# The second attention of a two-layer gated block: biases as a fifth matmul row, queries scaled and tokens normalised by GpSimd

## The chip, the cores and the metric

One NeuronCore of one Trainium2 chip runs the whole program. The metric is the device time of one execution in microseconds (us). Five engines work beside each other and meet only at semaphores: TensorE (PE in the rows, PEld for its weight loads), VectorE (DVE), ScalarE (ACT), GpSimd (POOL), and SyncE (SP), which here only issues transfers.

## The reference, cut to what matters

```
x = x + tanh(g_xattn[0]) * L0_xattn(layernorm(x), ctx, ...)
x = x + tanh(g_ffn[0])   * L0_ffn(layernorm(x), ...)
x = x + tanh(g_xattn[1]) * L1_xattn(layernorm(x), ctx, ...)      # the stage of this change
x = x + tanh(g_ffn[1])   * L1_ffn(layernorm(x), ...)

# L1_xattn: 800 tokens (8*100), 512 channels, 16 heads of 32, 2888 keys (8*361) for every token
q = (x @ Wq + bq) / sqrt(32)         # per head and token: step = max|q|/127, q = round(q/step)*step
k, v = split(cond @ Wkv + bkv)       # quantised in the same way (k by row, v by channel)
attn = softmax(q @ k.T)              # per row: step = max/255, rounded to 0..255 steps
out = (attn @ v) @ Wp + bp
```

## The kernel before

The program runs its stages one after the other: the first attention, the first feed-forward layer, a stage that makes keys and values of the context, the second attention (`layer1_attention`, the stage of the change), and a mixture of experts.

The second attention takes the 800 tokens in seven tiles: tiles 0 to 5 of 128 tokens, tile 6 of 32. A **unit** `u` is one head of one tile, 16 units to a tile; the last tile packs four heads to a unit, so there are 100 units. A unit's 2888 keys are cut into three pieces `s` of 1024, 1024 and 840. The softmax needs the row's maximum first, so the scores are made twice: `scores_max(u+1, s)` for the next unit, which VectorE reduces in `maximum`, and `scores_exp(u, s)` for this one, which ScalarE turns into integers from 0 to 255 in `exps`. GpSimd copies the integers to bf16, SyncE's queue transposes them by DMA (two transfers a unit), and TensorE multiplies them with the values three units later (`values`). The three score buffers `pS0` to `pS2` go round between the two kinds of scores, so that each of TensorE, VectorE and ScalarE waits on the other two within one unit: `scores_exp(u, 1)` waits until VectorE has reduced piece 0 of unit u+1, `scores_exp(u, 2)` until it has reduced piece 1, and `scores_exp(u+1, 0)` until it has reduced piece 2; `scores_max(u+1, 2)` waits for ScalarE's piece 0 of unit u, and so on.

The work that happens once per tile is put into certain units by the table `extra(u)`; I call the loop's pass over unit 16t+i **slot i** of tile t. All of it goes through one PSUM buffer `pX`, in the order of a list; `x_full` and `x_free` count its uses. In slot 2 TensorE turns the normalised tokens of the next tile (`x`); in slot 3 it turns the finished output of the tile before (`o`), and in slots 5 to 7 it projects it by `wp` in three column parts `y0` to `y2` of 192, 160 and 160 columns; in slots 8 to 10 it projects the next tile's queries by `wq` in the same three parts `q0` to `q2`; in slots 12 and 15 it turns the rounded queries (`q3a`, `q3b`). A projection is four fp32 matmuls, one for each 128 channels, two behind piece 1 and two behind piece 2. ScalarE copies `x`, `o`, `q3a` and `q3b` out of `pX` one slot later, between its pieces 0 and 1.

VectorE has the rest of this work. It normalises the next tile in slot 0 between pieces 1 and 2. One slot after each projection, between pieces 0 and 1, it takes the product out of `pX`: `add_O` adds the bias and then the gated sum to `X`, `take_q` adds the bias and reduces each head's absolute maximum. In slot 11 it makes the steps (`steps_q`, through the helper `fake_quant_steps`), and in slot 12 it scales and rounds the queries (`quantise_q`). In slot 2 `finish` divides the tile before by its sums. The weights `wq` and `wp` and the two biases, broadcast to 128 partitions, are loaded at the head of the stage.

## Time and profile before

| | |
|---|---|
| median of 3 runs | 1875.52 us (1875.43 to 1878.38) |
| profiled execution | 1880.28 us, of which the span from first to last instruction is 1878.5 us |
| the second attention, first weight load to last unit's bias | from 1084.97 to 1597.49 us of the span |
| tiles 0 to 5, between the first biases of their units | 72.81, 81.03, 78.82, 79.54, 78.20 and 77.37 us |
| busy share of the whole span | TensorE 86%, VectorE 59%, ScalarE 45%, GpSimd 18% |

The shares are means over stages with different limits; in this stage the engines' busy times have to be read slot by slot. A slot is measured here from the start of one unit's `d_nm` instruction on VectorE (the last thing it does for a unit) to the next one.

### The profile page before, as it was taken

What the parts mean: (1) busy time and instruction counts of PE and PEld (TensorE: products, weight loads), DVE (VectorE), ACT (ScalarE), POOL (GpSimd) and SP (SyncE); (2) the same over time, 40 slices, a digit from 0 to 9 for tenths busy, and PEclk for the clock granted to TensorE, in tenths of its full rate; (3) what the DMA queues carried; (4) which work ended last, traced back from release to release, by engine and by line L of the source; (5) the groups of instructions that cost most, each with busy time, mean ns of one, the idle gap of its engine ahead of it and who ended that gap; (6) DMA issues with size and microseconds to landing.
All of it is one profiled execution on the core that took longest, in us unless ns stands there. A gap on an engine that the chain in (4) does not pass through costs nothing. (4 is left out here: it accounts for less than half of the span.)

```text
span 1878.5 us, 26198 instructions
## 1 busy us (share of the span) xinstructions
PE 1615.0 (86%) x9011; PEld 912.6 (49%) x9011; DVE 1110.0 (59%) x2176; ACT 846.7 (45%) x1521; POOL 345.4 (18%) x374
## 2 busy tenths in 40 slices
PE   5899999999999998588999458888888888699993
PEld 1555555555555554475555224444343443547772
DVE  4564645455464544544777858888888888231112
ACT  1433443434343434440444328868778787212210
POOL 0000000000000000000000016656556566020013
PEclk9899999999999999799999759989899999789997
DMA  9100000000000000500110069989899899688974
GB/s 298 41 1 20 0 20 0 20 0 20 0 20 4 16 5 0 218 1 23 34 34 26 1 229 173 162 144 160 144 162 151 147 164 151 152 275 288 337 246 131
DMA packets 350957, 188.74 MB, mean 100 GB/s; under 512 B 306242, under 2 KB 312302, under 8 KB 350862
## 3 DMA queue, kind: packets, MB, share of 16 engines
q1 hardware_dynamic: 346574, 173.60, 39.7%
q0 software_dynamic: 4288, 13.90, 2.1%
q8 instruction: 56, 0.92, 0.2%
q14 instruction: 39, 0.32, 0.1%
HBM read 90.86 MB, written 21.23 MB: 60 GB/s over the span
## 5 line engine op out<-in xcount | busy, mean ns | idle before, releaser
L1140 PE MATMUL d_pS<-K3T,d_Q3T 96*128 96x512 bf16 (+1 forms) x1152 | 320.7, 390 | 73.1 <-DVE d_mx L1334 54.2
L1283 ACT ACTIVATE d_E<-d_pS,d_nm,d_qstep 128x1024 int16<-128x1024 f32 (+1 forms) x288 | 331.4, 1151 | 97.7 <-PE d_pS L1140 84.2
L1334 DVE TENSOR_REDUCE d_mx<-d_pS 128x1 f32<-128x1024 f32 (+1 forms) x300 | 340.5, 1155 | 36.9 <-PE d_pS L1140 30.6
L1246 POOL CAST d_I<-d_E 128x1024 bf16<-128x1024 int16 (+1 forms) x300 | 297.1, 999 | 220.1 <-ACT d_E L1283 173.8
L1140 PEld LDWEIGHTS d_pS<-K3T,d_Q3T 96*128 96x128 bf16 x1152 | 85.2, 100 | 233.6 <-DVE d_mx L1334 141.7
L351 ACT ACTIVATE a_P<-a_pS,a_nm,a_qscale 100x461 f32<-100x461 f32 x128 | 94.2, 736 | 229.4 <-DVE a_nm L458 229.3
L831 POOL MEMSET identb<- 128x128 bf16 x1 | 0.2, 204 | 855.9 <-POOLq L546 855.9
L456 DVE TENSOR_REDUCE a_mx<-a_pS 100x1 f32<-100x461 f32 x128 | 81.2, 634 | 102.8 <-PE a_pS L255 99.4
L223 PE MATMUL a_pR<-a_wq,a_xnT 128*100 128x512 f32 x256 | 121.4, 619 | 6.7 <-DVE a_qr L409 5.9
L254 PE MATMUL a_pS<-a_kT,a_qT 128*100 128x461 f32 x256 | 120.7, 553 | 4.6 <-ACT a_kT L347 2.6
L283 PE MATMUL a_pY<-a_wo,a_aT 128*100 128x512 f32 x256 | 115.8, 595 | 5.3 <-DVE a_aT L477 5.3
L273 PE MATMUL a_pV<-a_PTs,a_v 128*128 128x400 f32 (+2 forms) x256 | 95.2, 515 | 12.6 <-ACT a_PTs L362 12.4
L1829 DVE COPY e_y<-e_pO 128x512 f32<-128x512 f32 x28 | 19.4, 692 | 144.5 <-PE e_pO L1654 144.5
L1183 PEld LDWEIGHTS d_pV<-scratch,d_IT 128*128 128x128 bf16 (+1 forms) x2300 | 77.0, 98 | 29.6 <-issue 7.3
L865 PE MATMUL c_pK<-scratch 128*128 128x512 f32 (+1 forms) x184 | 83.9, 599 | 3.5 <-POOL identb L833 1.8
L865 PE MATMUL c_pV<-scratch 128*128 128x512 f32 (+1 forms) x184 | 82.7, 592 | 0.0
L211 PE MATMUL a_pR<-a_wkc,a_ctx 128*128 128x512 f32 (+1 forms) x288 | 73.8, 407 | 9.3 <-DVE a_wkc L396 9.3
L1642 PE MATMUL e_pH<-e_xsT,e_w 128*128 128x128 f32 (+1 forms) x672 | 80.4, 277 | 0.0
L1183 PE MATMUL d_pV<-scratch,d_IT 128*128 128x32 bf16 (+2 forms) x2300 | 78.2, 181 | 2.5 <-DMA d_IT<-d_I 2.5
L1642 PEld LDWEIGHTS e_pH<-e_xsT,e_w 128*128 128x128 f32 (+1 forms) x672 | 77.4, 185 | 0.6 <-issue 0.5
L263 PEld LDWEIGHTS a_pT<-ident,a_P 100*128 100x128 f32 (+2 forms) x512 | 51.1, 147 | 53.0 <-issue 35.8
L1654 PE MATMUL e_pO<-e_w,e_hT 128*128 128x512 f32 x168 | 76.6, 593 | 0.0
(298 smaller groups left out, 2441.3 us busy)
## 6 DMA issues: line engine op xcount, KB each, us to landing
e_w<-in_w SPq DMA_DIRECT2D x28, 704.0 KB, 7.3
e_w<-in_w SPq DMA_DIRECT2D x28, 512.0 KB, 8.4
xslot<-d_zero SPq DMA_DIRECT2D x28, 256.0 KB, 7.9
e_got<-xslot SPq DMA_DIRECT2D x28, 256.0 KB, 4.7
yslot<-e_y POOLq DMA_DIRECT2D x28, 256.0 KB, 6.9
a_kr<-in_ctxT SPq DMA_DIRECT2D x8, 722.0 KB, 4.0
scratch<-in_ctxF SPq DMA_DIRECT2D x11, 512.0 KB, 3.8
e_w<-in_w SPq DMA_DIRECT2D x28, 192.0 KB, 9.6
```

The lines of the kernel that those rows point to most:

```text
L223: mm = nc.tensor.matmul(out[0:n, :], lhs[c], rhs[c], start=(c == 0), stop=(c == KC - 1))
L254: nc.tensor.matmul(pS[h % 2][0:T, 0:KEYS0], qT[:, h, :], kT[:, h // REP, :], start=True, stop=False)
L273: mm = nc.tensor.matmul(pV[:, 0:REP * T], v_sb[0:n, c, g * HD:(g + 1) * HD], PTs[0:n, g % 2, c, :], start=(c == 0), stop=(c == 3))
L283: mm = nc.tensor.matmul(pY[0:T, :], aT[:, h, :], wo_sb[:, h, :], start=(h == 0), stop=(h == HQ - 1))
L351: nc.scalar.activation(P[:, i % 3, :], pS[i % 2][0:T, 0:KEYS0], ACT.Exp, bias=nm[:, i:i + 1], scale=qscale[:, i:i + 1], accum_out=den[:, i ...
L865: mm = nc.tensor.matmul(out[0:n, :], ctx_sb[i][:, d, 128 * c:128 * c + n], wkv[:, d, half * D:(half + 1) * D], start=(d == 0), stop=(d == ...
L1140: mm = nc.tensor.matmul(out[:, a:a + n], Q3T[:, i, :], K3T[:, i, key + a:key + a + n], start=True, stop=True)
L1183: mm = nc.tensor.matmul(out, IT[0:n, u % NIT, ch, :], rhs, start=(ch == 0), stop=(ch == NK - 1))
L1246: nc.gpsimd.tensor_copy(I[:, u % 2, key:key + keys], E[:, u % 2, key:key + keys]).then_inc(rounded, 1)
L1283: nc.scalar.activation(E[:, u % 2, key:key + keys], pE[s][:, 0:keys], ACT.Exp, bias=nm[:, u % 2:u % 2 + 1], scale=qpack[:, i:i + 1] if pac ...
L1334: nc.vector.tensor_reduce(mx[:, first + s:first + s + 1], pM[s][:, 0:PIECE[s][1]], AX, ALU.max)\
L1642: mm = nc.tensor.matmul(pH[k % 2][0:EROWS[m], 128 * m:128 * (m + 1)], w1_sb[b][:, c, m * 128:m * 128 + EROWS[m]], xsT[k % 2][:, c, :], sta ...
```

## The change

The biases are no longer broadcast and added by VectorE: they are loaded to one partition, and each projection gets a fifth matmul that multiplies a row of ones with the row of biases. The queries are copied out of `pX` by ScalarE (one slot after each product, between its pieces 0 and 1). VectorE reduces the 16 heads' maxima in one instruction in slot 11, now between pieces 1 and 2, and makes the steps there with scalar_tensor_tensor instructions that have a tensor of ones or of 1e-8 as second operand, in place of tensor_scalar. GpSimd multiplies the queries by the inverse steps behind its first piece of slot 12, and VectorE rounds them in slot 13 between pieces 0 and 1. GpSimd also normalises the tokens, behind its first piece of slot 0. `add_O` is one instruction that reads `pX` itself. The first half of the turned queries moves from slot 12 to slot 13, and for the last tile all 16 heads are turned and copied at once.

```diff
-        bq_sb, bp_sb = sb("bq", [128, D]), sb("bp", [128, D])
+        bq_sb, bp_sb, one = sb("bq", [1, D]), sb("bp", [1, D]), sb("one", [1, 128])
+        ones, tiny = sb("ones", [128, H1]), sb("tiny", [128, H1])
...
-            after = {2: "x", 8: "q0", 9: "q1", 10: "q2", 12: "q3a", 13 if t + 1 == LAST else 15: "q3b"}
+            after = {2: "x", 8: "q0", 9: "q1", 10: "q2", 13: "q3a"}
+            if t + 1 < LAST:
+                after[15] = "q3b"
...
-            sp.dma_start(bq_sb[:], bq.partition_broadcast(128)).then_inc(bias_in, 16)
-            sp.dma_start(bp_sb[:], bp.partition_broadcast(128)).then_inc(bias_in, 16)
+            sp.dma_start(bq_sb[:], bq.partition_broadcast(1)).then_inc(bias_in, 16)
+            sp.dma_start(bp_sb[:], bp.partition_broadcast(1)).then_inc(bias_in, 16)
...
-            def project(part, lhs, w, r, chunks):
+            def project(part, lhs, w, bias_row, r, chunks):
                 a, b = COLS[part]
                 for c in chunks:
-                    mm = nc.tensor.matmul(pX[0:r, 0:b - a], lhs[:, c, 0:r], w[:, c, a:b], start=(c == 0), stop=(c == KC - 1))
+                    nc.tensor.matmul(pX[0:r, 0:b - a], lhs[:, c, 0:r], w[:, c, a:b], start=(c == 0), stop=False)
                 if KC - 1 in chunks:
-                    mm.then_inc(x_full, 1)
+                    nc.tensor.matmul(pX[0:r, 0:b - a], one[:, 0:r], bias_row[:, a:b], start=False, stop=True).then_inc(x_full, 1)
...
         @block.gpsimd
         def _(pool):
+            def normalise(t):
+                r = rows(t)
+                nc.gpsimd.tensor_scalar(xn[0:r, :], X[0:r, t, :], mv[0:r, t, 0:1], rstd[0:r, t, :], ALU.subtract, ALU.mult)\
+                    .then_inc(xn_ready, 1)
+
+            def scale_q(t):
+
+                r = rows(t)
+                heads = lambda t_: t_[0:r, :].rearrange("p (h d) -> p h d", d=D1)
+                pool.wait_ge(qnew_ready, t + 1)
+                nc.gpsimd.tensor_tensor(heads(qb), heads(qb), qinv[0:r, :].unsqueeze(2).to_broadcast([r, H1, D1]), ALU.mult)\
+                    .then_inc(qm_ready, 1)
...
+                    t, i, packed = spot(u)
+                    if not packed and s == 0 and i == 0:
+                        normalise(t + 1)
+                    if not packed and s == 0 and i == 12:
+                        scale_q(t + 1)
...
+                if name in ("q0", "q1", "q2"):
+                    a, b = COLS[int(name[1])]
+                    nc.scalar.copy(qb[0:r, a:b], pX[0:r, 0:b - a]).then_inc(x_free, 1)
+                    if name == "q2":
+                        act.drain()
+                        act.sem_inc(qb_ready, 1)
...
-            def take_q(t, part):
+                step, inv, more = qstep[0:r, t % 2, :], qinv[0:r, :], ones[0:r, :]
+                dve.wait_ge(qb_ready, t + 1)
+                nc.vector.tensor_reduce(amax[0:r, :], heads(qb, r), AX, ALU.max, apply_absolute_value=True)
+                dve.drain()
+                nc.vector.scalar_tensor_tensor(step, amax[0:r, :], SCALE / 127.0, tiny[0:r, :], ALU.mult, ALU.max)
+                dve.drain()
+                nc.vector.reciprocal(inv, step)
+                nc.vector.scalar_tensor_tensor(nqstep[0:r, t % 2, :], step, -1.0, more, ALU.mult, ALU.mult)
+                dve.drain()
+                nc.vector.scalar_tensor_tensor(inv, inv, SCALE, more, ALU.mult, ALU.mult).then_inc(qnew_ready, 1)
...
-                nc.vector.tensor_tensor(y[0:r, a:b], pX[0:r, 0:b - a], bp_sb[0:r, a:b], ALU.add).then_inc(x_free, 1)
-                dve.drain()
-                nc.vector.scalar_tensor_tensor(X[0:r, t, a:b], y[0:r, a:b], gate[0:r, 1:2], X[0:r, t, a:b], ALU.mult, ALU.add)
+                nc.vector.scalar_tensor_tensor(X[0:r, t, a:b], pX[0:r, 0:b - a], gate[0:r, 1:2], X[0:r, t, a:b],
+                                               ALU.mult, ALU.add).then_inc(x_free, 1)
```

VectorE, slots 11 and 12 of tile 0, before. `d_mx` rows are the maxima of the score pieces, `d_top` and `d_nm` end a unit, `d_qb` holds the queries of the next tile:

```order
L1334 TENSOR_REDUCE d_mx<-d_pS 128x1
L1310 TENSOR_TENSOR d_qb<-d_pX,d_bq 128x160
L1313 TENSOR_REDUCE d_amax<-d_qb 128x5
L748 TENSOR_SCALAR d_qstep<-d_amax 128x16
L750 RECIPROCAL d_qinv<-d_qstep 128x16
L753 TENSOR_SCALAR d_qinv<-d_qinv 128x16
L1320 TENSOR_SCALAR d_nqstep<-d_qstep 128x16
L1334 TENSOR_REDUCE d_mx<-d_pS 128x1 x2
L1341 TENSOR_REDUCE d_top<-d_mx 128x1
L1346 TENSOR_SCALAR d_nm<-d_top,d_nqstep 128x1
L1334 TENSOR_REDUCE d_mx<-d_pS 128x1
L1326 TENSOR_TENSOR d_qb<-d_qb,d_qinv 128x512
```

Everything that makes the steps stands here between the maxima of pieces 0 and 1, and the scaling follows at the same place of the next slot.

VectorE, slot 11 of tile 0, in the changed kernel:

```order
L1360 TENSOR_REDUCE d_mx<-d_pS 128x1 x2
L1341 TENSOR_REDUCE d_amax<-d_qb 128x16
L1343 SCALAR_TENSOR_TENSOR d_qstep<-d_amax,d_tiny 128x16
L1345 RECIPROCAL d_qinv<-d_qstep 128x16
L1346 SCALAR_TENSOR_TENSOR d_nqstep<-d_qstep,d_ones 128x16
L1348 SCALAR_TENSOR_TENSOR d_qinv<-d_qinv,d_ones 128x16
L1360 TENSOR_REDUCE d_mx<-d_pS 128x1
L1367 TENSOR_REDUCE d_top<-d_mx 128x1
```

The steps now stand one piece later, behind one reduction of all heads; the scaling (L1326 before) has left VectorE.

TensorE, slots 9 and 10 of tile 0 in the changed kernel. `d_pS` rows are scores, `d_pV` the values, and `d_one` is the row of ones:

```order
L1106 MATMUL d_pX<-d_wq,d_xnT 128x160 x2
L1108 MATMUL d_pX<-d_bq,d_one 128x160
L1146 MATMUL d_pS<-K3T,d_Q3T 128x512 x4
L1189 MATMUL d_pV<-scratch,d_IT 128x32 x23
L1146 MATMUL d_pS<-K3T,d_Q3T 128x512 x4
L1106 MATMUL d_pX<-d_wq,d_xnT 128x160 x2
L1146 MATMUL d_pS<-K3T,d_Q3T 128x512
```

Before, the same place had no row of L1108; each of the six projections of a tile gains one. All else of TensorE stands as it did, but for the turned queries of slot 12, which stand in slot 13.

## Rows read from the trace of the kernel before

**Rows 1.** Stretches, tile 4: length, busy per engine (count), clock, DMA share, GB/s
```profile
1428.15:1506.35 78.20, 64.64 (x633) 33.59 (x632) 69.80 (x104) 61.89 (x101) 47.24 (x49) 0.98 0.93 155
```

**Rows 2.** Stretches of tile 2: slots 5-10; 11; 12; 13; 14; 15
```profile
1293.32:1322.07 28.75, 26.77 (x260) 16.72 (x259) 25.94 (x42) 22.67 (x37) 18.55 (x19) 1.00 1.03 167
1322.07:1329.68 7.61, 3.94 (x37) 1.66 (x36) 6.45 (x12) 3.38 (x7) 3.08 (x4) 0.76 1.03 154
1329.68:1335.51 5.83, 5.09 (x45) 2.54 (x44) 5.24 (x7) 4.08 (x7) 3.14 (x3) 0.72 0.38 72
1335.51:1339.68 4.17, 3.17 (x34) 1.21 (x32) 3.76 (x5) 3.81 (x6) 2.13 (x3) 1.00 0.73 137
1339.68:1344.55 4.87, 4.07 (x38) 1.72 (x39) 3.76 (x5) 4.44 (x9) 3.55 (x4) 1.00 0.73 135
1344.55:1348.61 4.06, 3.73 (x44) 1.90 (x43) 3.67 (x6) 3.74 (x7) 1.72 (x3) 1.00 1.18 153
```

**Rows 3.** Stretches: tile 4, 0-1; tile 0, 8-10 and 11; tile 1, 14-15; tile 5, 11
```profile
1428.15:1437.18 9.03, 7.12 (x71) 2.79 (x70) 8.40 (x11) 8.14 (x14) 6.57 (x8) 1.00 0.92 174
1150.66:1164.14 13.48, 12.87 (x130) 8.31 (x128) 12.17 (x19) 11.20 (x19) 8.54 (x10) 1.00 1.09 172
1164.14:1170.03 5.89, 3.93 (x37) 1.60 (x36) 5.09 (x11) 3.59 (x7) 3.73 (x5) 0.92 1.12 161
1257.67:1269.79 12.12, 11.69 (x81) 4.97 (x82) 7.70 (x10) 8.10 (x15) 6.37 (x7) 0.58 0.77 143
1558.88:1565.13 6.25, 3.99 (x38) 1.60 (x37) 5.39 (x11) 3.57 (x7) 2.98 (x3) 0.99 1.00 136
```

**Rows 4.** Timeline, slot 11 of tile 2: start, length, instruction [idle before <-releaser]
```profile
1324.35 1.04 POOL L1246 CAST d_I<-d_E 128x1024 bf16<-128x1024 int16 x1 [0.77 <-ACT d_E L1283]
1324.36 1.06 DVE L748 TENSOR_SCALAR d_qstep<-d_amax 128x16 f32<-128x16 f32 x1
1325.75 1.04 POOL L1246 CAST d_I<-d_E 128x1024 bf16<-128x1024 int16 x1 [0.36 <-ACT d_E L1283]
1326.17 0.65 DVE L753 TENSOR_SCALAR d_qinv<-d_qinv 128x16 f32<-128x16 f32 x1
1326.90 0.17 DVE L1320 TENSOR_SCALAR d_nqstep<-d_qstep 128x16 f32<-128x16 f32 x1
1328.47 2.16 PE L1140 MATMUL d_pS<-K3T,d_Q3T 96*128 96x512 bf16 x5 [3.67 <-DVE d_mx L1334]
```

**Rows 5.** Timeline, slot 12 of tile 1: the scaling beside a cast
```profile
1248.63 0.89 POOL L1246 CAST d_I<-d_E 128x840 bf16<-128x840 int16 x1 [3.51 <-ACT d_E L1283]
...
1249.27 0.79 DVE L1326 TENSOR_TENSOR d_qb<-d_qb,d_qinv 128x512 f32<-128x512 f32 x1
```

**Rows 6.** Groups by line, tiles 0 to 5: count, busy us, mean ns, idle before
```profile
L1246 POOL CAST d_I<-d_E 128x1024 bf16<-128x1024 int16 x191 | 200.4, 1055 | 176.0 <-ACT d_E L1283 135.2 <-DMA d_IT<-d_I 40.2
...
L1376 DVE SCALAR_TENSOR_TENSOR X<-d_y,gate,X 128x160 f32<-128x160 f32 x10 | 3.8, 384 | 1.3 <-issue 0.4
...
L1326 DVE TENSOR_TENSOR d_qb<-d_qb,d_qinv 128x512 f32<-128x512 f32 x5 | 3.6, 717 | 0.0
...
L1262 ACT COPY d_OT<-d_pX 128x512 f32<-128x512 f32 x5 | 2.9, 574 | 0.0
...
L1354 DVE RECIPROCAL d_rden<-d_dsum 128x16 f32<-128x16 f32 x5 | 1.3, 253 | 0.4
```

**Rows 7.** Timeline: a half projection of 192 columns, one of 160 (tile 2)
```profile
1295.56 0.82 PE L1101 MATMUL d_pX<-d_wp,d_OT 128*128 128x192 f32 x4
...
1299.97 0.71 PE L1101 MATMUL d_pX<-d_wp,d_OT 128*128 128x160 f32 x4
```

**Rows 8.** Timeline, head of the stage
```profile
1095.46 2.93 PE L1101 MATMUL d_pX<-d_wq,d_xnT 128*128 128x192 f32 x8 [7.97 <-DMA d_wp<-in_Wp]
...
1104.38 0.32 DVE L1310 TENSOR_TENSOR d_qb<-d_pX,d_bq 128x160 f32<-128x160 f32 x1 [2.19 <-PE d_pX L1101]
...
1107.08 0.96 DVE L1328 TENSOR_SCALAR d_q<-d_qb 128x1536 bf16<-128x1536 f32 x1
```

More of the change, by code:

```diff
@@ L1108, in project_q @@
                     pe.wait_ge(xnT_ready, t + 1)
-                project(part, xnT, wq, rows(t), chunks)
+                project(part, xnT, wq, bq_sb, rows(t), chunks)
             def project_O(t, part, chunks=range(KC)):
@@ L1114, in project_O @@
                     pe.wait_ge(OT_ready, t + 1)
-                project(part, OT, wp, rows(t), chunks)
+                project(part, OT, wp, bp_sb, rows(t), chunks)
             def turn_q(t, j):
@@ L1121, in turn_q @@
                 out = pX[:].bitcast(BF16)
-                for h in range(8):
+                for h in range(8 if t < LAST else H1):
                     mm = nc.tensor.transpose(out[0:96, h * r:(h + 1) * r],
@@ L1210, in _ @@
             pe.wait_ge(w_in, 32)
+            pe.wait_ge(bias_in, 32)
+            pe.wait_ge(one_ready, 1)
             for part in range(3):
@@ L1234, in _ @@
         def _(pool):
+            def normalise(t):
[8 more added lines that the diff above has]
+                    .then_inc(qm_ready, 1)
+            normalise(0)
+            nc.gpsimd.memset(one[:], 1.0).then_inc(one_ready, 1)
             nc.gpsimd.memset(zero[:], 0.0).then_inc(zero_ready, 1)
@@ L1250, in copy_extra @@
             def copy_extra(use):
-                if use is None or use[0] not in ("x", "o", "q3a", "q3b"):
+                if use is None or use[0] in ("y0", "y1", "y2"):
                     return
@@ L1399, in _ @@
             mm.then_inc(wp_ready, 1)
-            dve.wait_ge(bias_in, 32)
-            for part in range(3):
-                take_q(0, part)
             steps_q(0)
-            quantise_q(0)
+            round_q(0)
             for s in range(PARTS):
@@ L1413, in _ @@
                 take_extra(before)
-                if before == ("q2", t + 1):
-                    steps_q(t + 1)
-                if not packed and i == 12:
-                    quantise_q(t + 1)
+                if not packed and i == 13:
+                    round_q(t + 1)
                 if u + 1 < NU:
                     maximum(u + 1, 1)
-                if i == 0 and not packed:
-                    normalise(t + 1)
+                if i == 11 and not packed:
+                    steps_q(t + 1)
                 if i == 2 and t:
```

45 lines of the change are left out of this document (15 added, 30 removed).

## The prediction

> **What bounds the kernel now.** I began with the page's busy shares; over the span they say only that TensorE leads, and they mix stages. The stage of the change had to be read by itself. In tile 4 [rows 1] VectorE is busy 69.8 of 78.2 us, TensorE 64.6 and ScalarE 61.9: three engines between 79% and 89%, tied to each other by three score buffers. So I cut tile 2 into slots [rows 2]; a slot is one unit, and the stretches run from one unit's last VectorE instruction to the next one's.
>
> A slot with nothing extra takes 4.06 us (slot 15). Three kinds of slots are longer. (a) Slots 5 to 10, with projections: 28.75 us for six, in which TensorE is busy 26.77, VectorE 25.94. Here it is TensorE that has almost no room. (b) Slot 11: 7.61 us, VectorE busy 6.45, TensorE only 3.94, and its longest wait, 3.67 us, ends at VectorE's maximum [rows 4]. The timeline tells why: a tensor_scalar of 16 elements takes 1.06 us, ending just behind the GpSimd cast that started 0.01 us ahead of it, and the next takes 0.65 us beside the next cast; the third, with no cast beside it, takes 0.17. Tile 0 has this slot in 5.89 us [rows 3]; tiles 1, 3 and 4 take as long as tile 2. (c) Slots with a ScalarE copy of turned queries: slot 13 takes 4.17 us and slot 14, which holds nothing of its own, 4.87 [rows 2]: the copy comes due one slot later. Slots 0 and 1 together, with such a copy and also 1.06 us of normalising on VectorE, take 9.03 us [rows 3], the same as 13 and 14 together (9.04). So the normalising there is hidden behind the copy.
>
> TensorE's granted clock is 0.72 in slot 12 [rows 2], behind the long wait of slot 11: part of the slot ran at 1.2 GHz, the rest at 2.4. What that costs where VectorE is not late anyway is seen in slots 14 and 15 of tile 1: 12.12 us at a mean clock of 0.58, against 8.93 at full clock, so 3.2 us more [rows 3].
>
> **Part 1: the fifth matmul.** Half a projection of 192 columns takes 0.82 us and one of 160 takes 0.71 [rows 7]; each is two channel chunks, so a chunk is 0.41 or 0.355 us. I take the bias row at a chunk's price, as the same columns pass, though it contracts over one partition; no row shows so thin a product, so its bounds are 0 and that. The Trainium skill (TensorE: Matmul & The Clock Gate, "Why this matters for your kernels") says that a matmul over 32 rows takes as long as one over 128; no run here shows it. Per tile: two parts of 192 and four of 160, 2*0.41 + 4*0.355 = 2.24 us. TensorE then has 26.77 + 2.24 = 29.0 us of work in slots that took 28.75.
>
> **Part 2: what VectorE loses in slots 5 to 10.** Six tensor_tensors of some 0.32 us (L1310 in [rows 8]) and three partial maxima. That removes waits of TensorE, of which there are 1.98 us in these slots. But the queries now leave through ScalarE: by the 574 ns for 512 columns [rows 6] a copy of 160 to 192 is between 0.2 (in proportion) and 0.57; I take 0.3. It is issued only behind the exponential of piece 0, and the next half projection waits for it; I allow 0.25 us in each of slots 9 and 10. I take a third of the present idle time as staying: 29.0 + 0.65 = 29.65, **+0.9 us per tile**. Bounds: +0.26 (no idle left) and +2.2 (all of it stays).
>
> **Part 3: slot 11.** New on VectorE between pieces 1 and 2: one maximum over 512, 0.69 us (a pass of 512 elements, as L1326 without a wait, below), three scalar_tensor_tensors of 16 elements, taken at 0.2 (between the 0.17 of a tensor_scalar [rows 4] and the 384 ns of one of 160 [rows 6]), the reciprocal 0.25 [rows 6]: 1.54 us. Before, the slot of tile 0 held 1.4 us of such work and took 5.89; so 6.0 without port waits. Do the new forms wait for casts? They have two operands in SBUF. One row bears on it: L1326, a tensor_tensor with both inputs in SBUF, took 0.79 us with the last 0.25 us of a cast beside it [rows 5], where the mean of its five runs is 717 ns [rows 6], so that the other four average 0.70. So this kind can wait too, and the tensor form removes nothing by itself. The Trainium skill (SBUF — State Buffer, "Who interferes with whom") has the same as a rule: a VectorE instruction with two SBUF inputs contends with a GpSimd instruction that reads SBUF, as one in a 2-port mode does. By that rule the three instructions are as exposed as the three they replace, and what helps is only where the casts fall. In tile 2 the casts stand at 1324.35 and 1325.75; the new chain would reach its first small instruction near 1325.7 and its second near 1326.3. I take 0.35 us of waits: slot 11 = 6.35, **-1.25** in tiles 1 to 4, +0.45 in tile 0, +0.1 in tile 5 (6.25 now [rows 3]). Bounds: 6.0 and, with both waits as long as the two before (1.06 - 0.17 and 0.65 - 0.17 [rows 4]), 7.4.
>
> **Part 4: slots 12 and 13.** They take 5.83 + 4.17 = 10.0 us. Slot 12 loses 0.70 + 0.96 us of VectorE and goes to 4.06, plus the slow clock behind slot 11's wait. A wait of about 1.9 us remains there (1.54 plus gaps and port), and tile 0 shows a clock of 0.92 in slot 11 with such a wait [rows 3]. 3.4 us at half clock cost a third of the 3.2 us above, 1.05; I count half, 0.5. Slot 13 gets the rounding: 4.06 + 0.96 + 0.1 for gaps, and 0.15 for a cast in its way. Sum 4.56 + 5.27 = 9.8, -0.2. GpSimd's scaling: a cast is 1.03 ns per element [rows 6], so 512 elements are 0.53 us with one input and 1.06 with two; bounds 0.5 and 2.1, I take 1.1. It must fit before slot 13's rounding, some 2.3 us behind the cast that precedes it, so it is hidden; it pushes the casts of pieces 1 and 2 back by 0.7 us, which ScalarE does not feel for two units. Without that cover it costs its excess over 2.3 us. The Trainium skill (GPSIMD Engine Reference, 3.1) gives 4497 ns for 2048 elements of such an add; scaled that is an estimate of 1.1 us.
>
> **Part 5: slots 14 to 1.** Turned queries leave in slots 14 and 0. By the pattern of 13 and 14, slots 14 and 15 take 9.04 (now 8.93), slots 0 and 1 9.04 (now 9.03): +0.1. The normalising is worth nothing. In tile 5 one copy instead of two saves some 0.6.
>
> **Part 6: head and tail.** The head waits 7.97 us for the weights [rows 8]. Two broadcasts of 256 KB fall away, some 1.3 to 2.4 us of transfer; I take 1.8. Three bias rows at the head's slow pace (2.93 us for four chunks of 192, so 0.73, and 0.61 for each of 160) add 2.0. From the end of L1310 at 1104.4 to the rounding at 1107.08 + 0.96 were 3.65 us; now copy 0.27, maximum 0.69, steps 0.85, GpSimd 1.1, rounding 0.96 and seven handovers of 0.1 make 4.55: +0.9. Head: +1.1. Tail: the last tile's three bias rows stand bare, one more for tile 5, less one tensor_tensor: +1.0.
>
> **The sum.** Tile 0: slots 8 to 10 +0.85 (TensorE 12.87 busy of 13.48 [rows 3], 1.12 added), slot 11 +0.45, rest +0.1: +1.4. Tiles 1 to 4: +0.9 - 1.25 - 0.2 + 0.1 = -0.45 each, -1.8. Tile 5: +0.9 + 0.1 - 0.6 = +0.4. Head and tail +2.1. Total **+2.1 us**. The profiled execution took 1880.28 us and would take 1882.4; its 4.8 us over the median of 1875.52 belong to the execution, so the forecast for the median is **1877.6 us**. A measurement of this kernel can tell some 0.2% (3.75 us), so this is no change.
>
> **Rivals.** *Faster: TensorE fills its gaps.* If slots 5 to 10 sit at TensorE's 29.0 (+0.25), slot 11 at 6.0 (-1.6), slot 12 at 4.06 with the clock held (-1.8) and slot 13 at 5.0 (+0.85), a tile gains 2.3 us; five tiles, -11.5, with +2.1 for the ends: 1866. For it speaks that VectorE sheds some 5 us of 69.8 per tile; against it that three engines stand within 8 us of each other. Chance 0.30. *Slower: the casts meet the small instructions and the rounding.* The place is VectorE in slots 11 and 13. Slot 11 at 7.4 (+1.05 on my figure) and a whole cast, 0.9 us, ahead of the rounding (+0.75, more likely since GpSimd's scaling pushes the casts of slot 12 toward it): 1.8 us per tile over the forecast, 10.8 over six: 1888. It decides once the two exceed my 0.5 us of waits by 0.3 us per tile. Speaking for it: the same collision happens in slot 11 of tile 2 now [rows 4]. Chance 0.27. *The GpSimd multiply takes over 2.3 us*, and the rounding waits for it, too: 1895, chance 0.03. The forecast with its own range of 1872 to 1884 has 0.40.
>
> **Numbers.** Range 1865 to 1888: the faster rival in, most of the slower. Faster by over 0.2% 0.33 (its rival and a little of the forecast), within 0.2% 0.31, slower 0.36 (its rivals and the upper third of the forecast).
>
> **What would show it.** TensorE's busy time of slots 5 to 10 near 29.0 and their length near 29.65; L1108 at 0.35 to 0.41 us per row; slot 11 near 6.35 with VectorE's small instructions at 0.2 us except where a cast runs; slot 12 near 4.1 to 5; slots 14 and 15 at 9.0; GpSimd's multiply near 1.1 us. I am wrong if a bias row is far cheaper than a chunk, if the aftermath of the copies goes with VectorE's load, or if the small instructions wait for whole casts.

## The result, and the profile after

The changed kernel takes 1900.95 us (median of 4 runs, 1896.65 to 1904.16) beside 1875.97 for the kernel before on the same chip: a ratio of 1.0129, 95% interval 1.0107 to 1.0151. Forecast were 1877.6 us and a range up to 1888. The change makes the kernel slower by some 1.3%, and the forecast is wrong. The size is less sure than the interval says: in four later comparisons the kernel before had medians from 1878.3 to 1882.9 us, beside which 1900.95 is 1.0 to 1.2% slower, and the two profiled executions differ by 1.1%.

The profiled execution has a span of 1898.7 us, 20.2 more than before. From the first transfer of the stage (1084.97 before, 1082.46 after) to the first bias of VectorE, the head, it takes 36.6 us in place of 31.0; the loop over tiles 0 to 5 takes 485.1 in place of 467.8. The last tile and the tail of the stage take 0.4 us more and the mixture of experts 0.7 less, so that everything behind the loop is 0.3 shorter, and the stages ahead, which the change does not touch, were 2.5 shorter in this execution. So +5.6 us are at the head (forecast +1.1) and +17.4 in the loop (forecast 0).

The stretches of tile 2, the view of [rows 2], now with slots 0 and 1 of tile 3 behind them. Columns: length; busy time of PE, PEld, DVE, ACT and POOL, each with its count; PEclk; DMA share; GB/s:

```profile
1300.49:1330.47 29.98, 29.71 (x271) 18.12 (x270) 24.45 (x36) 23.42 (x39) 18.60 (x19) 1.00 0.96 159
1330.47:1337.74 7.27, 4.33 (x38) 1.56 (x38) 6.33 (x10) 4.01 (x9) 3.85 (x4) 0.92 0.73 143
1337.74:1342.93 5.19, 5.14 (x35) 1.99 (x34) 3.76 (x6) 3.19 (x5) 2.69 (x3) 0.50 0.57 109
1342.93:1348.49 5.56, 5.55 (x45) 2.68 (x44) 4.72 (x6) 3.74 (x7) 2.86 (x4) 0.65 0.71 139
1348.49:1352.52 4.03, 3.02 (x34) 1.11 (x31) 3.67 (x6) 3.68 (x6) 2.42 (x3) 1.00 0.62 117
1352.52:1358.43 5.91, 5.53 (x46) 2.80 (x47) 3.85 (x6) 4.56 (x9) 3.60 (x4) 0.71 0.86 165
1358.43:1362.35 3.92, 2.91 (x33) 1.11 (x31) 3.66 (x5) 3.57 (x6) 3.27 (x4) 1.00 0.71 136
1362.35:1368.08 5.73, 5.38 (x37) 2.11 (x38) 3.86 (x6) 4.46 (x9) 4.57 (x5) 0.64 0.80 140
```

In slots 5 to 10 (first line) TensorE is busy 29.71 of 29.98 us: it is the bound, with 2.94 us more work than in [rows 2] where the bias rows were priced at 2.24. From slot 12 on the clock column speaks: 0.50 in slot 12, 0.65 in slot 13, 0.71 in slot 15 and 0.64 in slot 1 of tile 3. Before, slots 11 and 12 of this tile had 0.76 and 0.72 [rows 2], slots 13 to 15 had 1.00, and slots 0 and 1 of tile 3 had 0.97 and 0.69.

Slot 11 of tile 2, from its timeline, to set beside [rows 4]:

```profile
1334.35 0.18 DVE L1343 SCALAR_TENSOR_TENSOR d_qstep<-d_amax,d_tiny 128x16 f32<-128x16 f32 x1
1334.53 1.92 POOL L1270 CAST d_I<-d_E 128x1024 bf16<-128x1024 int16 x2 [0.54 <-ACT d_E L1318]
...
1334.77 0.82 DVE L1346 SCALAR_TENSOR_TENSOR d_nqstep<-d_qstep,d_ones 128x16 f32<-128x16 f32 x1
...
1335.67 0.81 DVE L1348 SCALAR_TENSOR_TENSOR d_qinv<-d_qinv,d_ones 128x16 f32<-128x16 f32 x1
...
1337.48 1.04 PE L1146 MATMUL d_pS<-K3T,d_Q3T 96*128 96x512 bf16 x2 [2.35 <-DVE d_mx L1360]
```

Two casts stand back to back, and each of the two last step operations lasts until one of them ends: 0.82 and 0.81 us for what took 0.18 ahead of them.

The head of the stage in the timeline. GpSimd's first instruction, the normalising, starts 9.15 us behind the stage's first transfer; it has nothing ahead of it, and the wait is put down to issue. The projection starts at 13.3 us, though the weights were there by 7.9 us (VectorE's first work on `wp`, which waits for them, starts then), against 10.5 us before [rows 8]:

```profile
1082.46 0.38 SPq L1066 DMA_DIRECT2D d_wq<-in_Wq  x1
1091.61 2.09 POOL L1245 TENSOR_SCALAR d_xn<-X,mv,rstd 128x512 f32<-128x512 f32 x1 [35.56 <-issue]
...
1095.80 2.90 PE L1106 MATMUL d_pX<-d_wq,d_xnT 128*128 128x192 f32 x8 [0.87 <-ACTq L1293]
```

### The profile page after: what moved, and what is told of

Its sections match the earlier page's. It is cut to its first block and busy times, and to the rows that moved or that the text cites. A ratio compares the mean times of both kernels' runs of the same rounds, so it can differ in the third digit from the quotient of the medians.

```text
span 1898.7 us, 26277 instructions
## 1 busy us (share of the span) xinstructions
PE 1650.2 (87%) x9095; PEld 924.9 (49%) x9095; DVE 1090.2 (57%) x2108; ACT 849.6 (45%) x1541; POOL 364.6 (19%) x389
## 5 line engine op out<-in xcount | busy, mean ns | idle before, releaser
L1146 PE MATMUL d_pS<-K3T,d_Q3T 96*128 96x512 bf16 (+1 forms) x1152 | 332.3, 409 | 55.2 <-DVE d_mx L1360 35.7
```

The costliest lines, as they stand in the source:

```text
L1146: mm = nc.tensor.matmul(out[:, a:a + n], Q3T[:, i, :], K3T[:, i, key + a:key + a + n], start=True, stop=True)
```

## The experiments

All numbers of slots are means over tiles 1 to 4, in us, each slot measured from one unit's bias instruction to the next as in the prediction; "half" is the time in the loop at the lower clock level of 1.2 GHz, added up from the clock records. The loop is that of the one profiled execution; kernels alike in the loop but for the form of three small operations (the changed one and the third experiment) differ there by 0.1 us. "Stage" is the whole second attention, from its first transfer to the first instruction of the stage behind it. "Ratio" is against the kernel before, run in turn on the same chip.

The ratio holds more than the edits. The stages ahead of this one are the same code in all these kernels, and took from 1079.0 us (e5) to 1085.5 (e15) in the profiled executions. Like kernels have ratios of 1.0129 (changed), 1.0093 (e3) and 1.0128 (e13). So a difference of 0.4% between two ratios is not put down to an edit here; the times inside the stage are what the readings rest on.

| kernel | ratio | 95% | head | loop | stage | half | 0+1 | 5-11 | 12+13 | 14+15 |
|---|---|---|---|---|---|---|---|---|---|---|
| before | 1 | | 31.0 | 467.8 | 542.2 | 51 | 9.57 | 36.53 | 9.89 | 9.72 |
| changed | 1.0129 | 1.0107-1.0151 | 36.6 | 485.1 | 565.6 | 98 | 10.00 | 37.26 | 10.55 | 10.20 |
| e1 vector norm | 1.0090 | 1.0067-1.0113 | 31.9 | 486.0 | 561.6 | 99 | 10.06 | 37.26 | 10.37 | 10.21 |
| e2 no rows | 1.0000 | 0.9980-1.0020 | 32.6 | 467.8 | 544.6 | 88 | 9.89 | 34.34 | 9.83 | 10.46 |
| e3 constants | 1.0093 | 1.0064-1.0122 | 37.2 | 485.1 | 566.2 | 95 | 10.17 | 37.24 | 10.48 | 10.29 |
| e4 fill 11 | 1.0051 | 1.0036-1.0066 | 37.2 | 474.0 | 555.2 | 34 | 9.94 | 37.26 | 8.96 | 9.51 |
| e5 rows K=128 | 1.0019 | 1.0000-1.0037 | 35.9 | 473.9 | 552.0 | 81 | 9.89 | 35.67 | 10.25 | 9.44 |
| e6 rows bf16 | 1.0025 | 0.9996-1.0053 | 35.1 | 473.8 | 552.1 | 78 | 9.93 | 35.64 | 9.82 | 10.00 |
| e7 PSUM steps | 1.0064 | 1.0039-1.0090 | 37.3 | 474.2 | 556.6 | 77 | 10.07 | 36.05 | 9.83 | 9.60 |
| e8 fill 0, 11 | 1.0053 | 1.0030-1.0076 | 37.1 | 471.4 | 550.9 | 30 | 9.07 | 37.26 | 8.96 | 9.71 |
| e9 before + rows | 1.0086 | 1.0069-1.0104 | 31.5 | 485.8 | 562.7 | 82 | 9.58 | 37.97 | 10.82 | 9.65 |
| e10 before + PSUM | 0.9996 | 0.9981-1.0011 | 30.5 | 466.6 | 541.6 | 51 | 9.14 | 34.81 | 12.79 | 8.11 |
| e11 three mends | 0.9940 | 0.9924-0.9957 | 30.5 | 466.4 | 537.7 | 79 | 9.97 | 34.45 | 9.93 | 10.51 |
| e12 and fill 0 | 0.9931 | 0.9912-0.9951 | 30.5 | 457.4 | 528.7 | 51 | 9.02 | 34.46 | 9.66 | 9.61 |
| e13 rows K=64 | 1.0128 | 1.0087-1.0169 | 35.7 | 486.3 | 566.0 | 96 | 10.23 | 37.27 | 10.26 | 10.34 |
| e14 rows first | 1.0137 | 1.0093-1.0180 | 34.5 | 490.2 | 568.6 | 113 | 10.12 | 37.51 | 10.54 | 10.21 |
| e15 adds | 0.9966 | 0.9945-0.9988 | 31.4 | 464.3 | 538.9 | 85 | 9.95 | 34.13 | 9.76 | 10.23 |
| e16 vector norm | 0.9977 | 0.9954-1.0000 | 31.1 | 467.8 | 539.6 | 85 | 10.16 | 34.47 | 9.84 | 10.25 |

**e1: the normalising back on VectorE.**

```diff
-                nc.gpsimd.tensor_scalar(xn[0:r, :], X[0:r, t, :], mv[0:r, t, 0:1], rstd[0:r, t, :], ALU.subtract, ALU.mult)\
+                nc.vector.tensor_scalar(xn[0:r, :], X[0:r, t, :], mv[0:r, t, 0:1], rstd[0:r, t, :], ALU.subtract, ALU.mult)\
...
-                    if not packed and s == 0 and i == 0:
-                        normalise(t + 1)
+                if i == 0 and not packed:
+                    normalise(t + 1)
```

> The changed kernel with the normalising alone moved back to VectorE: at the head ahead of the steps, in the loop in slot 0 between the second and third piece's maxima. Theory GpSimd (its 2.08 us multiply-add in slot 0 keeps the rounding copies, and so the casts and slot 1, late; its late first instruction keeps the head late): slot 1 falls from 5.95 to about 4.8, slot 0 rises from 4.1 to about 4.9, first maxima to head about 2.5 us sooner, together 1890 us against 1901. Theory rows (the bias rows are what slows it): only the head gains, 1898. Theory clock (what counts is half-clock time after a TensorE wait): gain follows whether the half-clock stretch that starts in slot 15 and 1 goes, 1890 if it does, 1898 if not.

The head falls from 36.6 to 31.9 us, and the loop stays (486.0). GpSimd's late start and its 2.09 us were 4.7 us of the head; in the loop the 2.07 us that it takes for a normalising cost nothing, against my first theory. The whole stage is 4.0 us shorter; the medians (1899.8 us, and 1900.8 for e3) are too close to show it. In all ten kernels that begin the stage on GpSimd with this instruction it starts 9.1 to 11.0 us behind the first transfer. The late start does not belong to the engine: a memset stands there now and starts with the stage. Nor does it come wherever this instruction is the first of its kind in the stage: in e11 that one stands in slot 0 of tile 0, and starts as the cast ahead of it ends (1115.24 us, the cast 1114.20 and 1.04 long). What GpSimd does in those 9 us is not shown.

```profile
1082.70 0.19 POOL L1251 MEMSET d_one<- 1x128 f32 x1 [26.42 <-POOLq L784]
```

**e2: no bias rows.** Leaves the biases out of both projections.

```diff
...
-                    nc.tensor.matmul(pX[0:r, 0:b - a], one[:, 0:r], bias_row[:, a:b], start=False, stop=True).then_inc(x_full, 1)
+                    mm.then_inc(x_full, 1)
```

> The changed kernel without the fifth product of each projection: the biases are left out of the computation. My prediction priced them at 2.24 us a tile, some 13.5 us in all; slots 5 to 10 grew by 1.2 us against the kernel before. Theory rows: slots 5 to 10 of tile 2 fall from 29.98 to about 28.5, 1890 us. Theory clock alone: the rows are hidden by VectorE there and the long half-clock stretches stay, 1899 us.

The loop falls by 17.4 us to 467.8, that of the kernel before, and the ratio to 1.000. That the two loops are equal is chance: tiles 1 to 4 together are 4.5 us shorter than before, and tile 0 is 4.2 longer. The loop holds 33 rows, since tile 0 has no output of a tile before it to project. Slots 5 to 11, in which six rows lie, fall from 37.26 to 34.34: 0.49 us for each row. Of these 2.92 us, 2.36 lie in slots 5 to 10 and 0.57 in slot 11. Its half-clock time, 88 us, is hardly below the changed kernel's 98, so this gain is TensorE's own work. The head gains 4.0 us. The rows' own time there was 2.8 (1.00 + 0.90 + 0.90), and the clock gives 2.0 more: the two projections of 160 columns take 1.60 and 1.35 us, and 2.50 each in the changed kernel. GpSimd started 0.7 us later in this execution, which takes part of it back.

**e3: steps with constants in place of tensors.**

```diff
-                nc.vector.scalar_tensor_tensor(step, amax[0:r, :], SCALE / 127.0, tiny[0:r, :], ALU.mult, ALU.max)
+                nc.vector.tensor_scalar(step, amax[0:r, :], SCALE / 127.0, 1e-8, ALU.mult, ALU.max)
...
```

> The changed kernel with the three small step operations back from tensor form to tensor-with-constant form, at the same place in slot 11. Theory port (both forms on fp32 in SBUF wait for the casts that hold the shared port): no change, 1900 us within 3, slot 11 within 0.3 of 7.27. Theory form (the tensor form with two SBUF inputs is what waits): slot 11 falls to about 5.9, the half-clock stretch behind it with it, 1888 us. Before had the constant form and slot 11 of 7.6 us, which speaks for the first.

Nothing moves: slot 11 is 7.27, the loop 485.1. The two last step operations take 0.83 and 0.81 us in both forms, so both meet the casts in the same way, and the tensor form neither helps nor hurts.

**e4: idle products at the end of slot 11.**

```diff
+    FILL = {11: 9}
...
+                for _ in range(FILL[i]):
+                    nc.tensor.matmul(pX[:], Q3T[:, i, :], K3T[:, i, 0:512], start=True, stop=True)
```

> The changed kernel with nine extra bf16 products of 512 columns into the idle bank at the end of slot 11 of tiles 0 to 4, some 1.9 us of work that nothing reads, in the place where TensorE now waits 2.35 us. Theory clock: the 10.2 us at half clock behind slot 11 of each of these tiles go, slots 12 and 13 fall from 10.75 to about 9.0, 1893 us. Theory waits (VectorE and GpSimd set those slots, the clock is a bystander): no change or slower by up to 3 us.

Nine products more in each of tiles 0 to 4, 0.215 us apart, and the loop is 11.2 us shorter. Half-clock time falls from 98 to 34 us; slots 12+13 from 10.55 to 8.96. TensorE's wait in slot 11 costs nothing by itself (the slot still takes 7.28); it is paid for in the slots behind it. The loop by itself, of the changed kernel and of this one, PEclk third from the end:

```profile
1119.05:1604.19 485.14, 428.46 (x3789) 209.88 (x3791) 396.03 (x558) 371.65 (x616) 299.92 (x299) 0.90 0.82 148
```

```profile
1120.57:1594.54 473.97, 416.32 (x3834) 206.55 (x3836) 397.27 (x557) 372.38 (x616) 300.50 (x299) 0.96 0.86 152
```

**e5: the row over 128 partitions.**

```diff
-        bq_sb, bp_sb, one = sb("bq", [1, D]), sb("bp", [1, D]), sb("one", [1, 128])
+        bq_sb, bp_sb, one = sb("bq", [128, D]), sb("bp", [128, D]), sb("one", [128, 128])
...
-            nc.gpsimd.memset(one[:], 1.0).then_inc(one_ready, 1)
+            nc.gpsimd.memset(one[:], 1.0 / 128.0).then_inc(one_ready, 1)
```

> The changed kernel with the bias product over all 128 partitions instead of one: a weight of 1/128 everywhere against the bias broadcast over the partitions. Leaving the rows out gave 20 us back, 0.56 us for each of 36, while a product over 128 partitions adds 0.35 (160 columns) or 0.41 (192). Theory narrow (a product over one partition among products over 128 costs extra, its weights not loading beneath its neighbour): slots 6, 7 and 10 fall by about 0.2 each, the loop by about 7 us, 1893 us. Theory passes (only columns count): no change in the loop, 1900 us, and the head about 0.5 us longer for the larger transfer.

The loop falls by 11.2 us. Filling the partitions more than halves the price: slots 5 to 11 hold six rows at (35.67 - 34.34)/6 = 0.22 us. Timelines show the same at one row. In the changed kernel, the row and the score product behind it:

```profile
1232.29 0.71 PE L1106 MATMUL d_pX<-d_wp,d_OT 128*128 128x160 f32 x4
1232.93 0.53 PE L1108 MATMUL d_pX<-d_bp,d_one 1*128 1x160 f32 x2
1233.40 1.04 PE L1146 MATMUL d_pS<-K3T,d_Q3T 96*128 96x512 bf16 x4
```

and with 128 partitions:

```profile
1237.72 0.71 PE L1106 MATMUL d_pX<-d_wq,d_xnT 128*128 128x160 f32 x4
1238.27 0.43 PE L1108 MATMUL d_pX<-d_bq,d_one 128*128 128x160 f32 x2
1238.54 1.03 PE L1146 MATMUL d_pS<-K3T,d_Q3T 96*128 96x512 bf16 x4
```

From half projection to score product it is 1.11 us over one partition and 0.82 over 128: the narrow row starts 0.09 later, and what stands behind it starts another 0.20 later. This is no single case. At full clock, from the first product of a half projection to the score product behind it, the medians over the loop are (160 columns; 192 columns):

| behind the half projection | 160 | 192 | the row by itself |
|---|---|---|---|
| no row (e2) | 0.55 | 0.65 | |
| a row over 1 partition (changed) | 1.10 | 1.26 | 0.55; 0.61 |
| over 64 (e13) | 1.11 | 1.27 | 0.56; 0.62 |
| over 128 (e5) | 0.82 | 0.98 | 0.27; 0.33 |
| over 1, bf16 (e6) | 0.81 | 0.93 | 0.26; 0.28 |

Half a projection is two chunks in 0.55 or 0.65 us, so a chunk takes 0.27 or 0.33: a row over 128 partitions costs a chunk, and a row over one partition costs two. The slots grow a little less than this (0.49 and 0.22 us a row); TensorE is not the bound at every place in them.

**e6: the row in bf16**, one partition as in the change, biases rounded to bf16 by GpSimd at the head.

```diff
-                project(part, xnT, wq, bq_sb, rows(t), chunks)
+                project(part, xnT, wq, bq_b, rows(t), chunks)
...
+            nc.gpsimd.tensor_copy(bq_b[:], bq_sb[:])
```

> The changed kernel with the bias rows and their ones in bf16 (the biases rounded to bf16): one instruction per row instead of the two of fp32. Theory passes (fp32 is what makes a row dear): the row costs a quarter to a half of 0.56 us, slots 6, 7 and 10 fall by 0.3 or more each, the loop by 11 to 15 us, 1887 us. Theory switch (each row is dear through its place, waiting for the products ahead to drain, whatever its type): no more than 0.1 per slot, 1897 us.

As good as e5 (loop 473.8). An fp32 row is two instructions in the trace, a bf16 row one:

```profile
1240.17 0.71 PE L1107 MATMUL d_pX<-d_wq,d_xnT 128*128 128x160 f32 x4
1240.81 0.24 PE L1109 MATMUL d_pX<-d_bq_b,d_one 1*128 1x160 bf16 x1
1240.98 1.04 PE L1147 MATMUL d_pS<-K3T,d_Q3T 96*128 96x512 bf16 x4
```

It starts late as the narrow fp32 row does (0.64 behind its half projection) but the next product follows 0.17 behind it. "Type" and "few partitions" are both true, and either mend is enough. Both at once, bf16 over 128 partitions, was not run.

**e7: the steps in the idle bank.** Maximum, step and inverse are written to unused columns of pX; step and negative step go to SBUF from there. The lines that these replace are left out.

```diff
...
+                pa, ps_, pi = (pX[0:r, 16 * n:16 * n + H1] for n in range(3))
+                nc.vector.tensor_reduce(pa, heads(qb, r), AX, ALU.max, apply_absolute_value=True)
...
+                nc.vector.tensor_scalar(ps_, pa, SCALE / 127.0, 1e-8, ALU.mult, ALU.max)
+                nc.vector.tensor_scalar(step, pa, SCALE / 127.0, 1e-8, ALU.mult, ALU.max)
...
+                nc.vector.reciprocal(pi, ps_)
+                nc.vector.tensor_scalar(nqstep[0:r, t % 2, :], ps_, -1.0, None, ALU.mult)
...
+                nc.vector.tensor_scalar(inv, pi, SCALE, None, ALU.mult).then_inc(qnew_ready, 1)
```

> The changed kernel with maximum, step and inverse of slot 11 kept in the idle bank of PSUM, so that no small operation reads two fp32 inputs from SBUF, or one and writes SBUF; one small operation more (the step is written twice). Theory port (what makes the small operations 0.8 us is the casts' hold on the shared port): each falls to 0.1 to 0.25 us, slot 11 from 7.27 to about 5.9, TensorE's wait there goes and most of the half-clock stretch with it, 1887 us. Theory queue (the operations are late because of what VectorE does in order, or the reduction sets it): slot 11 stays above 6.9, 1899 us.

```profile
1337.56 1.92 POOL L1270 CAST d_I<-d_E 128x1024 bf16<-128x1024 int16 x2 [0.54 <-ACT d_E L1318]
1337.71 0.27 DVE L1347 RECIPROCAL d_pX<-d_pX 128x16 f32<-128x16 f32 x1
1337.88 0.16 DVE L1348 TENSOR_SCALAR d_nqstep<-d_pX 128x16 f32<-128x16 f32 x1
1338.12 0.17 DVE L1350 TENSOR_SCALAR d_qinv<-d_pX 128x16 f32<-128x16 f32 x1
```

With both casts running beside them, the operations take 0.16 and 0.17 us where they took 0.82 and 0.81, and the constants are not what does it (e3). Slot 11 is 6.07, and 1.2 us of it had been these waits. TensorE's wait there falls from 2.35 to 1.14 us. Here a shorter wait of TensorE also means less half-clock time (77 us in place of 98): slots 12+13 are 0.7 shorter, the loop 11.0.

**e8: idle products in slot 0 too** (five, in tiles 1 to 4). The edit is shown against e4.

```diff
-    FILL = {11: 9}
+    FILL = {0: 5, 11: 9}
```

> The filled kernel (nine idle products at the end of slot 11) with five more at the end of slot 0 of tiles 1 to 5, where TensorE waits 1.0 to 1.4 us for ScalarE. Theory clock: slot 1 falls from 5.95 to about 4.86, as in the one tile of the filled kernel that had no half-clock stretch there, another 4 us, 1888 us. Theory waits (slot 1 is set by GpSimd's normalising ahead of its copies): no change from 1892 us.

Slots 0+1 fall from 9.94 to 9.07, the loop by 2.6 us beside e4. The ratios of the two (1.0053, 1.0051) do not tell them apart, so the kernel's time shows no gain; the slots show that GpSimd's normalising is not what sets slot 1.

**e9: the bias rows alone, in the kernel before.**

> The kernel before with the bias rows alone: both projections get their product over one partition, VectorE copies q out of PSUM in place of adding, and the step to X reads PSUM with one instruction in place of two. Everything else of the change stays away. Theory rows (taken out of the changed kernel they gave back 20 us): slots 5 to 10 and 11 and 12 grow together by some 3 us a tile against the kernel before, less up to 1 us a tile that VectorE saves: 1888 to 1898 us. If instead the rows cost only because slots 11 to 13 of the changed kernel had been shortened: under 1882 us.

```diff
+                    nc.tensor.matmul(pX[0:r, 0:b - a], one[:, 0:r], bias_row[:, a:b], start=False, stop=True).then_inc(x_full, 1)
...
-                nc.vector.tensor_tensor(qb[0:r, a:b], pX[0:r, 0:b - a], bq_sb[0:r, a:b], ALU.add).then_inc(x_free, 1)
+                nc.vector.tensor_copy(qb[0:r, a:b], pX[0:r, 0:b - a]).then_inc(x_free, 1)
```

The edit is that of the change in project(), with VectorE copying q and adding y from PSUM in one instruction. The loop grows by 18.0 us and the ratio is 1.0086. Put in (18.0) and taken out (17.4), the rows move the loop alike: without them the changed kernel's loop is no slower than before. They are not all that it could win back: e4 and e7 take 11 us each out of the same loop with the rows in place.

**e10: the steps in PSUM alone, in the kernel before.**

```diff
-                fake_quant_steps(nc, dve, amax[0:r, :], step, qinv[0:r, :], SCALE)
...
+                nc.vector.tensor_scalar(ps_, amax[0:r, :], SCALE / 127.0, 1e-8, ALU.mult, ALU.max)
...
+                nc.vector.tensor_scalar(qstep[0:r, t % 2, :], ps_, 1.0, None, ALU.mult)
+                nc.vector.reciprocal(pi, ps_)
```

> The kernel before with its step operations kept in the idle bank of PSUM (one operation more, each of 0.1 to 0.25 us instead of 0.65 and 1.06). Theory port: slot 11 of tiles 1 to 4 falls from 7.6 to 6.4 or less, the loop by 6 to 10 us, 1868 us. Theory that the kernel before hid these waits behind TensorE: no change, 1876 us.

Slot 11 falls from 7.60 to 5.90, as theory port says, and next to nothing is won (loop 1.2 us shorter, ratio 0.9996): slots 12+13 grow from 9.89 to 12.79, while slots 14+15 fall from 9.72 to 8.10. In slot 12 of tile 2 VectorE does:

```profile
1326.17 0.79 DVE L1331 TENSOR_TENSOR d_qb<-d_qb,d_qinv 128x512 f32<-128x512 f32 x1
1327.04 1.64 DVE L1333 TENSOR_SCALAR d_q<-d_qb 128x1536 bf16<-128x1536 f32 x1
1328.60 2.15 DVE L1339 TENSOR_REDUCE d_mx<-d_pS 128x1 f32<-128x1024 f32 x2
...
1329.86 0.88 PE L1140 MATMUL d_pS<-K3T,d_Q3T 96*128 96x512 bf16 x2 [2.59 <-DVE d_mx L1339]
```

The rounding now meets a cast (1.64 us instead of 0.96), and TensorE waits 2.59 us there. Before, its longest waits in slots 11 and 12 of this tile were 3.67 and 0.74 us; now they are 2.22 and 2.59, and the clock is 0.62 in slot 13, where it was 1.00. The wait has moved by a slot. This may be where scaling on GpSimd and rounding a slot later are worth something, since the same PSUM steps in the changed kernel (e7) did save time; no run separates the two moves.

**e11 and e12: mends together** (the edits of e5 and e7, and the first normalising on VectorE; e12 with FILL = {0: 5}).

```diff
+            def normalise(t):
+                r = rows(t)
+                nc.vector.tensor_scalar(xn[0:r, :], X[0:r, t, :], mv[0:r, t, 0:1], rstd[0:r, t, :], ALU.subtract, ALU.mult)\
+                    .then_inc(xn_ready, 1)
...
+            normalise(0)
```

> The changed kernel with three mends at once: bias product over 128 partitions, steps in PSUM, and the first normalising on VectorE (in the loop it stays on GpSimd). Singly they gave 11.2 us and 11.0 us in the loop, and 4.7 us at the head. If they add: 1874 us, level with the kernel before. If the half-clock stretches take part of it back, as they took the gain of the other edits: 1880 us.

> The same with five idle products at the end of slot 0 of tiles 1 to 5. Theory clock: slot 1 falls from 5.9 to 4.9 where no half-clock stretch begins, 4 to 5 us less than without them, 1870 us. Otherwise no difference to the kernel without them.

1868.4 and 1864.9 us, ratios 0.994 and 0.993, better than forecast (1874 and 1870). Against the kernel before, e11's stage is 4.5 us shorter (head 0.4, loop 1.4, last tile and tail 2.7) and e12's 13.5 (0.4, 10.4 and 2.7). So e11's ratio says more than its stage does: 4.8 of the 9.9 us between its profiled execution and the one before lie in the stages ahead, which no edit touches. e12's gain is mostly its loop, the shortest seen:

```profile
1113.65:1571.06 457.41, 409.21 (x3809) 206.62 (x3811) 387.40 (x564) 372.90 (x616) 299.06 (x299) 0.94 0.90 157
```

**e13 and e14: 64 partitions; the row first.** The first two lines are e13's, the last two e14's.

```diff
+        bq_sb, bp_sb, one = sb("bq", [64, D]), sb("bp", [64, D]), sb("one", [64, 128])
...
+            nc.gpsimd.memset(one[:], 1.0 / 64.0).then_inc(one_ready, 1)
...
+                if 0 in chunks:
+                    nc.tensor.matmul(pX[0:r, 0:b - a], one[:, 0:r], bias_row[:, a:b], start=True, stop=False)
```

> The changed kernel with the bias product over 64 partitions (weights of 1/64). If the price goes by whether the weights fill all partitions, a row costs 0.56 as with one partition, the loop stays at 485 us, 1900 us. If it goes by the count of partitions, about half way, 479 us. If only very few are dear, 474 us as with 128.

> The changed kernel with the bias row (one partition, fp32) put first in each group instead of last. If the place matters, since behind the row stands the semaphore and the change to bf16 products: a row costs 0.35 to 0.45, the loop 478 us or less. If narrow weights among wide ones cost the same anywhere: loop 485 us, 1900 us.

64 partitions cost what one does (slots 5 to 11: 37.27; loop 486.3), so the price does not go by their number from 1 to 64, and is down at 128. Between these no row was tried; the products around a row run over 128 partitions (projections, values) and 96 (scores).

```profile
1244.38 0.71 PE L1106 MATMUL d_pX<-d_wq,d_xnT 128*128 128x160 f32 x4
1245.02 0.54 PE L1108 MATMUL d_pX<-d_bq,d_one 64*128 64x160 f32 x2
1245.48 0.82 PE L1146 MATMUL d_pS<-K3T,d_Q3T 96*128 96x512 bf16 x3
```

At the front the row is no cheaper, and the loop 5 us longer. The place is not the cause. The Trainium skill (TensorEngine Tiling (Array Packing), "Key Properties") says: "Changing tiling mode (not just tile) drains the TensorE", and its "Available Configurations" are modes of 128, 64 and 32 rows. These runs fit it, if a row over 1 or 64 partitions is run in a narrower mode than the products around it: those two cost 0.49 us, one over 128 costs 0.22. Whether the mode changes, and whether it is a drain and not something else that narrow weights bring, no run here separates. The cause of the narrow row's price stays open at this depth.

**e15 and e16: what the other parts are worth once mended.** e15 is e11 with VectorE's adds in place of the rows; e16 is e11 with all normalising on VectorE.

```diff
+                nc.vector.tensor_tensor(qb[0:r, a:b], pX[0:r, 0:b - a], bq_sb[0:r, a:b], ALU.add).then_inc(x_free, 1)
...
+                nc.vector.tensor_tensor(y[0:r, a:b], pX[0:r, 0:b - a], bp_sb[0:r, a:b], ALU.add).then_inc(x_free, 1)
```

> The three-fold mended kernel (1868 us) without bias rows: VectorE adds the biases as in the kernel before (q while it leaves PSUM, y ahead of the step to X), steps still in slot 11 and in PSUM, GpSimd still scales and normalises. TensorE is freed of 36 products of 0.27 us, 9.7 us at most; VectorE takes 0.35 for q in place of ScalarE's copy and 0.36 more for each y. If TensorE bounds slots 5 to 12: 1860 us. If VectorE does once it has them back: 1866 to 1872 us.

> The three-fold mended kernel with the normalising on VectorE in the loop too. My prediction said that moving it is worth nothing, and in the changed kernel it moved the loop by 0.8 us. Same here: 1868 us within 3. If GpSimd's 2.07 us in slot 0 hold back its copies and with them slot 1: slots 0 and 1 together 9.0 instead of 10.2, 1862 us.

e15's loop is 2.1 us shorter and e16's 1.4 longer than e11's; the medians of both (1873.6 and 1874.3) are above e11's, but their ratios (0.9966 and 0.9977, against 0.9940) have intervals that overlap with e11's. By the whole stage the three are within 1.9 us (537.7, 538.9 and 539.6). Neither mended rows nor GpSimd's normalising is shown to be worth anything.

## Why the prediction was wrong

Four steps failed: the price of a row (Part 1), the waits for casts in slot 11 (Part 3), the half clock behind that slot (Parts 4 and 5), and GpSimd's start at the head (Part 6).

**Part 1, the fifth matmul, is the step that failed first.** It took a row "at a chunk's price", 0.355 to 0.41 us, and gave 0 and that as bounds. A row takes 0.55 or 0.61 us on TensorE and lengthens slots 5 to 11 by 0.49, above the upper bound: 2.9 us per tile in place of 2.24, and 17.4 us for the 33 of the loop with what follows (e2, e9). The chunk's price itself was read too high: a half projection of 160 columns is 0.71 us long in the timeline, but the next product starts 0.55 behind its start, so a chunk is 0.27 us, and 0.33 for 192 columns. A row at a chunk's price is what 128 partitions give (e5); one partition costs twice that. The words "though it contracts over one partition" named the unknown and then bounded it from below only. The rule that the prediction takes from the Trainium skill (TensorE: Matmul & The Clock Gate, "Why this matters for your kernels"), that 32 rows take as long as 128, does not hold here for 1 and for 64 (0.49 against 0.22 us, e13 and e5); 32 itself was not run.

**Part 2.** Slots 5 to 10 of tile 2 came to 29.98 (forecast 29.65), TensorE busy 29.71 (29.0). That VectorE's relief gives time back was right: without rows these slots take 27.6, 1.3 below before, on average. That the six slots came out close is in part luck: the rows lengthen them by 2.36 us, near the 2.24 of the forecast, because 0.57 us of the rows' price falls into slot 11. A copy by ScalarE takes 0.28 for 160 columns, as the 0.3 of the forecast.

**Part 3, the port waits, was mis-sized.** Slot 11 came to 7.27 instead of 6.35. The waits allowed were 0.35 us; they are 1.2 (e7), and without them the slot is 6.07, as the 6.0 of the forecast. I placed the casts of pieces 0 and 1 beside the new chain and left out the third piece's, which follows the second without a gap (x2 in the timeline above), so that both later operations have a cast beside them, and 0.82 and 0.81 us stand where 0.18 would. Two facts were right: the tensor form waits too (e3), and 7.27 is inside the bounds of 6.0 and 7.4. The rival "the casts meet the small instructions" came true in its first half; its second, a cast ahead of the rounding, did not.

**Part 4.** Slots 12+13 came to 10.75 in tile 2 instead of 9.8. The half-clock share was "count half", 0.5 us; e4 takes 1.6 us out of these slots by keeping TensorE busy, so the clock costs three times what was counted. GpSimd's multiply takes 1.05 (forecast 1.1) and is hidden: right. Rounding behind it takes 0.95 and found no cast in its way.

**Part 5.** Forecast 9.04 each for slots 14+15 and 0+1; measured 10.2 and 10.0. Where the clock stays full they take 9.11 (e4, tiles 0 to 2 and 4) and 9.07 (e8). The pattern of the copies was right, and the clock was left out of it altogether. It was left out of the baseline too: tiles 2 and 4 were taken for all, with 8.93 and 9.03, where the means of tiles 1 to 4 before are 9.72 and 9.57. "The normalising is worth nothing" held in the loop (e1, e16).

**Part 6.** The weights landed earlier, by 2.6 us where 1.8 was forecast (no run shows the transfer of the two biases alone), but the head waited for GpSimd's first instruction (4.7 us, e1), which no row of before could price, and which I should have bounded: a chain that moves to an engine with nothing yet done on it. With the normalising on VectorE the head is 0.9 us longer than before, beside a forecast of 1.1. For the last tile and the tail +1.0 was forecast, and +0.4 came.

**In sum**, per tile (means of tiles 1 to 4) the change costs 2.6 us where -0.45 was forecast:

| slots | forecast | measured | what the miss is |
|---|---|---|---|
| 5 to 10 | +0.9 | +1.06 | rows, nearly met by the relief |
| 11 | -1.25 | -0.32 | waits for casts, and the rows' last part |
| 12+13 | -0.2 | +0.66 | half clock |
| 14+15 | +0.1 | +0.47 | half clock |
| 0+1 | 0 | +0.42 | half clock |
| 2 to 4 | 0 | +0.33 | not looked into |

The same by cause: taking the rows out gives back 3.7 us a tile, with what follows them, in place of 2.24; everything else is -1.1 (before to e2) in place of -2.7, since the waits for casts stayed and the loop's half-clock time went from 51 to 98 us. Tile 0 came to +3.2 (forecast +1.4) and tile 5 to +3.7 (+0.4). None of my slower rivals had a row dearer than a chunk, none had the clock lost in every tile, and the range ended 13 us short. The changed kernel lies nearest to the rival at 1895, but GpSimd's multiply, that rival's reason, took 1.05 us and was hidden.
